# Splitting the opening of a cross-attention layer into token pieces

**Profile.** The page is one execution under the profiler, slowest core; times in us unless marked ns, Lnnn a source line. Parts: engine busy times, 40 slices in busy tenths (PEclk is TensorE's granted clock), DMA queues, the critical chain, the costliest instruction groups (busy, mean ns, idle before and its releaser), DMA issues.

```text
span 1235.4 us, 16581 instructions
## 1 busy us (share of the span) xinstructions
PE 1186.4 (96%) x5948; PEld 915.9 (74%) x5948; DVE 805.8 (65%) x1511; ACT 671.7 (54%) x1562; POOL 419.9 (34%) x515
## 2 busy tenths in 40 slices
PE   8989989999999999899999999999999999999997
PEld 5546546667776777688888888877888888888765
DVE  4457767677766784756666567764565666667856
ACT  2245741577777883355555555643455556556621
POOL 3413434577776762022222232310122222323100
PEclk9999999999999999899999999999999999999998
DMA  8774412875788677221112122212211121210101
GB/s 293 176 176 128 160 67 102 307 198 104 154 210 246 154 143 193 68 59 60 60 46 67 43 66 63 61 51 59 70 59 44 46 66 60 66 63 27 59 1 68
DMA packets 72849, 127.93 MB, mean 104 GB/s; under 512 B 11640, under 2 KB 30968, under 8 KB 70072
## 3 DMA queue, kind: packets, MB, share of 16 engines
q1 hardware_dynamic: 53024, 73.90, 19.6%
q0 software_dynamic: 17296, 48.26, 15.6%
q10 hardware_dynamic: 2448, 4.72, 1.1%
HBM read 150.37 MB, written 26.48 MB: 143 GB/s over the span
## 4 chain that ended last, share of the span: by engine, by line
PE 79%; DVE 7%; DMA 5%; ACT 3%; issue 3%; POOL 1%; SPq 1%; ACTq 0%; POOLq 0%; DVEq 0%
PE bank L466 48%; PE bank L1200 10%; PE bank L1988 7%; PE bank L1964 4%; PE bank L678 2%; DMA moe<-ys,token_out 2%; PE bank L692 2%; PE bank L1260 1%; PE bank L2303 1%; PE bank L644 1%; PE bank L659 1%; PE bank L1221 1%; DMA x<-in_x 1%; DMA q0st<-m0T 1%; DMA q_rows<-q0T_lo 1%
## 5 line engine op out<-in xcount | busy, mean ns | idle before, releaser
L1956 POOL TENSOR_SCALAR p<-p,mx 128x256 f32<-128x256 f32 x256 | 163.2, 654 | 522.4 <-DVE mx L1950 522.4
L1167 DVE TENSOR_TENSOR wf_lo<-wf_raw,wf_hi 128x512 fp32r<-128x512 f32 x188 | 121.6, 689 | 35.7 <-ACT wf_hi L1161 33.4
L1942 ACT ACTIVATE p<-bank,mx 128x256 f32<-128x256 f32 x256 | 118.1, 486 | 10.7 <-DVE mx L1932 10.6
L466 PE MATMUL bank<-xnA_hi,w1q_hi 128*128 128x512 f32 x288 | 118.6, 412 | 3.7 <-DVE xnA_lo L460 3.2
L1161 ACT ACTIVATE wf_hi<-wf_raw 128x512 fp32r<-128x512 f32 x192 | 110.1, 626 | 11.7 <-DMA wf_raw<-in_wffn,weight_row 11.7
L466 PE MATMUL bank<-xnA_hi,w1q_lo 128*128 128x512 f32 x288 | 114.7, 398 | 0.0
L466 PE MATMUL bank<-xnA_lo,w1q_hi 128*128 128x512 f32 x288 | 114.1, 396 | 0.0
L1971 ACT ACTIVATE p1T_hi<-bank 128x512 fp32r<-128x512 f32 x128 | 75.2, 596 | 65.6 <-PE bank L1964 65.6
L1896 ACT ACTIVATE q1T_hi<-bank 128x512 fp32r<-128x512 f32 x64 | 38.3, 598 | 132.4 <-PE bank L466 132.4
L466 PE MATMUL bank<-w1o_hi,a1T_hi 128*128 128x512 f32 x256 | 105.2, 411 | 0.1
L1902 DVE TENSOR_TENSOR q1T_lo<-bank,q1T_hi 128x512 fp32r<-128x512 f32 x64 | 44.2, 691 | 93.3 <-ACT q1T_hi L1896 93.3
(11 more groups left out here) (338 smaller groups left out, 2963.7 us busy)
## 6 DMA issues: line engine op xcount, KB each, us to landing
w_raw<-in_wq SPq DMA_DIRECT2D x64, 256.0 KB, 2.6
w_raw<-in_wo SPq DMA_DIRECT2D x64, 256.0 KB, 2.7
moe<-xn SPq DMA_DIRECT2D x2, 2304.0 KB, 10.9
returned<-moe SPq DMA_DIRECT2D x8, 512.0 KB, 7.2
q0st<-q_rows SPq DMA_DIRECT2D x14, 256.0 KB, 4.5
x<-in_x SPq DMA_DIRECT2D x8, 256.0 KB, 5.3
ctx<-in_ctxT SPq DMA_DIRECT2D x2, 1024.0 KB, 10.2
q_rows<-q0T_hi ACTq DMA_DIRECT2D x8, 256.0 KB
```

The costliest lines, as they stand in the source:

```text
L466: ins = nc.tensor.matmul(ps, a, b, start=(n == 0), stop=(n == len(pairs) - 1))
L1167: nc.vector.tensor_tensor(wf[m % 2][1][:, a, c, :], raw[m % STREAMS][:, a, c, :], wf[m % 2][0][:, a, c, :].bitcast(F32), ALU.subtract).the ...
L1942: ins = nc.scalar.activation(pr1[s % 2][:, h, :], banks.of(("s1", s, n))[:, hh * 2 * P:(hh + 1) * 2 * P], ACT.Exp, bias=m[:, UH + h:UH + h ...
L1956: ins = nc.gpsimd.tensor_scalar(pr1[s % 2][:, h, :], pr1[s % 2][:, h, :], m[:, 3 * UH + h:3 * UH + h + 1], 1.0, ALU.mult, ALU.mult)
```

**Starting point.**

| | us |
|---|---|
| median of 3 runs | 1235.54 |
| lowest, highest | 1235.32, 1237.14 |
| profiled execution | 1236.74 |
| its span | 1235.4 |
| TensorE busy in it | 1186.4 |
| VectorE busy | 805.8 |
| ScalarE busy | 671.7 |
| GpSimd busy | 419.9 |

**Task.**

```python
x = x + _L0_xattn_ref(_layernorm(x, axis=-1), ctx_4096, ctx_4096, ...)
x = x + _L0_ffn_ref(_layernorm(x, axis=-1), ...)
x = x + _L1_xattn_ref(_layernorm(x, axis=-1), ctx_4096, ...)
x = x + _L1_ffn_ref(_layernorm(x, axis=-1), ...)

def _L0_xattn_ref(query, key, value, Wq, bq, Wk, bk, Wv, bv, Wo, bo):
    Q = query @ Wq + bq
    K = key @ Wk + bk
    V = value @ Wv + bv
    ...
    w = jax.nn.softmax(jnp.einsum('bhgqd,bhkd->bhgqk', Q, K) * scale, axis=-1)
    y = jnp.einsum('bhgqk,bhkd->bhgqd', w, V)
    ...
    return y @ Wo + bo
```

**Patch.** Half 0 is treated as three pieces of one, one and two batches, half 1 stays one piece (`PIECES`). Each piece has its own keys and queries, with semaphores that say when it is stored. The high parts are stored by ScalarE's queue and the low parts by SyncE's. Batch 0's tokens and context columns are loaded first. Ahead of the first unit stand pieces 0 and 1 and, of piece 2, the keys and two of four query blocks; the rest of piece 2, all values, half 1's normalisation, keys and queries come among units 0 to 26, half 1's products in steps of two matmuls. The loads and the splitting of the output weights come later, and GpSimd spreads the first two batches' values ahead of them.

```diff
-        QUERY_AT = {KV0 + 2: 1, KV0 + 4: 2, LEAD_S + 5: 3}
-        QUERY_OUT_AT = {3: 0, KV0 + 3: 1, KV0 + 5: 2, LEAD_S + 6: 3}
+        QUERY_AT = {KV0 + 3: (3, 0), KV0 + 5: (3, 1), KV0 + 7: (3, 2), KV0 + 9: (3, 3), 1: (2, 2), 3: (2, 3)}
+        OUT_WEIGHT_AT = {2 * KV0 + 3 + k: k for k in range(KT)}
+        KEYS_AT = {KV0 + 1: 3}
+        STATS1_AT, SQRT1_AT, TURN1_AT = 0, 4, 5
...
+        PIECES = [(0, 0, P), (0, P, 2 * P), (0, 2 * P, HT), (1, 0, HT)]
+        KEYS_STORED = (("st_k", 32), ("st_q3", 32 + 32 * KT), ("st_q0", 32 + 32 * KT), ("st_q1", 32))
+        QUERIES_STORED = (("st_q2", 32 * KT), ("st_q3", 32 + 32 * KT), ("st_q0", 32 + 32 * KT), ("st_q_half1", 32 * KT))
+
+        def keys_out(queue, piece, c):
+            half, first, last = PIECES[piece]
+            queue.dma_start(k_rows[half, :, c, :, first:last],
+                            k0T[half][c][:, first:last].bitcast(F32)).then_inc(S[KEYS_STORED[piece][0]], 16)
...
         def sync_attention0():
             load = nc.sync.dma_start
             load(consts[:, :], A["consts"]).then_inc(S["ld_consts"], 16)
-            for b in range(HB):
-                load(x[:, b, :], A["x"][b]).then_inc(S[f"rows_in{b}"], 16)
-            load(wq[:, :, :], A["wq0"]).then_inc(S["ld_wq0"], 16)
+            load(x[:, 0, :], A["x"][0]).then_inc(S["rows_in0"], 16)
             load(wkv[:, 0], A["wkv0"][:, 0]).then_inc(S["ld_wk0"], 16)
-            load(ctxT[0][:, :, :], A["ctxT"][0]).then_inc(S["ld_ctx00"], 16)
+            load(ctxT[0][:, :, 0:P], A["ctxT"][0, :, :, 0:P]).then_inc(S["ld_wk0"], 16)
             load(bq[:, :], A["bq0"]).then_inc(S["ld_bqk0"], 16)
             load(bk[:, :], A["bk0"]).then_inc(S["ld_bqk0"], 16)
+            load(wq[:, :, :], A["wq0"]).then_inc(S["ld_wq0"], 16)
+            for b in range(1, HB):
+                load(x[:, b, :], A["x"][b]).then_inc(S[f"rows_in{b}"], 16)
+            load(ctxT[0][:, :, P:HT], A["ctxT"][0, :, :, P:HT]).then_inc(S["ld_ctx00"], 16)
...
+            for piece in range(2):
+                keys_lo_out(piece)
+                for m in range(KT):
+                    queries_lo_out(piece, m)
+                keys_in(piece)
+                queries_in(piece)
+                if piece == 0:
+                    for b in range(HB, B):
+                        load(x[:, b, :], A["x"][b]).then_inc(S["ld_x_rest"], 16)
+                    load(ctxT[1][:, :, :], A["ctxT"][1]).then_inc(S["ld_ctx01"], 16)
+            keys_lo_out(2)
             for m in range(KT):
-                if m == 2:
-                    keys_in(0)
-                queries_in(0, slice(m, m + 1))
-            keys_in(1)
-            queries_in(1)
-            maxima(0)
+                queries_lo_out(2, m)
             keys_in(2)
             queries_in(2)
             queries_in(3)
-            sp.wait_ge(S["k0_lo"], 2)
-            keys_out(nc.sync, 1)
+            maxima(0)
+            keys_lo_out(3)
+            queries_lo_out(3, 0)
+            load(bo[:, :], A["bo0"].broadcast_to([P, D])).then_inc(S["ld_wbo0"], 16)
+            load(wo_raw[:, :, :], A["wo0"]).then_inc(S["ld_wbo0"], 16)
+            queries_lo_out(3, 1)
             maxima(1)
+            queries_lo_out(3, 2)
+            queries_lo_out(3, 3)
             keys_in(3)
             maxima(2)
...
-        VALUES_AT = {KV0 - 1: (HB, HB + 1), KV0: (HB + 2,), KV0 + 1: (HB + 3,)}
+        VALUES_AT = {**{HB + k: k for k in range(HB)}, **{3 * KV0 - 1 + k: HB + k for k in range(HB)}}
...
# TensorE
-            for k in range(HB):
+            norm_turn(0, 0, 0)
+            keys(0, 7)
+            for m, n in enumerate((4, 5, 6, 0)):
+                query(0, m, n)
+            for k in range(1, HB):
                 norm_turn(0, k, k)
-            query(0, 0, 4)
-            query(0, 1, 5)
-            keys(0, 7)
-            query(0, 2, 0)
-            query(0, 3, 1)
-            for b, n in enumerate((2, 3, 4, 5)):
-                values(b, n)
-            for k, n in enumerate((7, 2, 3, 4)):
-                norm_turn(1, k, n)
-            keys(1, 5)
-            query(1, 0, 7)
+            keys(1, 7)
+            for m, n in enumerate((4, 5, 6, 0)):
+                query(1, m, n)
+            keys(2, 1)
+            for m, n in enumerate((2, 3)):
+                query(2, m, n)
...
+                if j + 1 in KEYS_AT:
+                    keys(KEYS_AT[j + 1], 5, range(KT // 2))
+                if j in KEYS_AT:
+                    keys(KEYS_AT[j], 5, range(KT // 2, KT))
+                if j < KV0 and j in QUERY_AT:
+                    query(*QUERY_AT[j], 7 if j == 1 else 4)
+                if j > KV0 and j + 1 in QUERY_AT:
+                    query(*QUERY_AT[j + 1], 7, range(KT // 2))
+                if j > KV0 and j in QUERY_AT:
+                    query(*QUERY_AT[j], 7, range(KT // 2, KT))
+                if j in VALUES_AT:
+                    b = VALUES_AT[j]
+                    values(b, VALUES_BANK[b] if b < HB else next(srs))
+                if 0 <= j - TURN1_AT < HB:
+                    norm_turn(1, j - TURN1_AT, (4, 5, 7, 4)[j - TURN1_AT])
...
# ScalarE, query: half 1 overwrites the buffer of pieces 0 to 2
                 if half:
-                    act.wait_ge(S[f"st_q{m}"], 32)
+                    for stored, count in QUERIES_STORED[:3]:
+                        act.wait_ge(S[stored], count)
...
# VectorE
+            dve.wait_ge(S["rows_in0"], 16)
+            norm_stats(0, 0)
+            norm_recip(0, 0, 1)
+            norm_scale(0, 0)
+            for k in range(1, HB):
                 dve.wait_ge(S[f"rows_in{k}"], 16)
                 norm_stats(0, k)
-            norm_recip(0)
-            for k in range(HB):
+            norm_recip(0, 1, HB)
+            for k in range(1, HB):
                 norm_scale(0, k)
+            for piece in range(2):
+                keys(piece)
+                for m in range(KT):
+                    query(piece, m)
+            keys(2)
+            for m in range(2):
+                query(2, m)
...
# GpSimd
+            pool.wait_ge(S["zeroed"], KRING + 5)
+            values_spread(0)
+            values_spread(1)
             for k in range(KT):
                 pool.wait_ge(S["w0_hi"], k + 1)
                 nc.gpsimd.tensor_tensor(wo[1][:, k, :], wo_raw[:, k, :], wo[0][:, k, :].bitcast(F32),
                                         ALU.subtract).then_inc(S["out0_ready"], 1)
-            pool.wait_ge(S["zeroed"], KRING + 5)
-            values_spread(0)
-            values_spread(1)
             out_bias(0)
             out_bias(1)
```

More of the change, by code:

```diff
@@ L404, in norm_stats, with norm_sqrt, norm_recip @@
             nc.vector.bn_aggr(moments[:, b, :], stats[:, b, :]).then_inc(S["moments"], 1)
-        def norm_sqrt(g):
+        def norm_sqrt(g, first=0, last=HB):
             b = norm_tile(g, 0)
             act.wait_ge(S["ld_consts"], 16)
[L409 to L413, removed]
+            act.wait_ge(S["moments"], HB * g + last)
+            nc.scalar.activation(rstd[:, b + first:b + last], moments[:, b + first:b + last, 1], ACT.Sqrt,
+                                 bias=eps).then_inc(S["norm_sqrt"], 1)
+        def norm_recip(g, first=0, last=HB):
             b = norm_tile(g, 0)
-            dve.wait_ge(S["norm_sqrt"], g + 1)
-            vstep.step(nc.vector.reciprocal(rstd[:, b:b + HB], rstd[:, b:b + HB]))
+            dve.wait_ge(S["norm_sqrt"], g + 2 if last == HB else 1)
+            r = rstd[:, b + first:b + last]
+            vstep.step(nc.vector.reciprocal(r, r))
         def norm_place(g, k):
@@ L491, in quarter, with queries_out, piece_of @@
             return slice(n * P, (n + 1) * P)
[L493 to L501, removed]
+        PIECES = [(0, 0, P), (0, P, 2 * P), (0, 2 * P, HT), (1, 0, HT)]
[5 more added lines that the diff above has]
+                            k0T[half][c][:, first:last].bitcast(F32)).then_inc(S[KEYS_STORED[piece][0]], 16)
+        def queries_out(queue, piece, m, c):
+            half, first, last = PIECES[piece]
+            queue.dma_start(q_rows[half, 4 * m:4 * m + 4, :, c, :, first:last].rearrange("n h d t -> (n h) d t"),
+                            q0T[c][:, m, first:last].bitcast(F32)).then_inc(S[QUERIES_STORED[piece][0]], 16)
+        def piece_of(b):
+            return 3 if b >= HB else min(b, 2)
         def maxima_in(queue, b):
@@ L522, in sync_attention0 @@
                      kbd[0][QROWS:QROWS + MROWS, :, :, :].bitcast(F32)).then_inc(S[f"ld_k0{s}"], 16)
[L523 to L527, removed]
             def keys_in(b):
@@ L531, in keys_in @@
                 sp.wait_ge(S["zeroed"], b % KRING + 1)
-                sp.wait_ge(S["st_k"], 32 * (half + 1))
+                stored, count = KEYS_STORED[piece_of(b)]
+                sp.wait_ge(S[stored], count)
                 if b >= KRING:
@@ L541, in keys_in, with queries_in @@
                              S[f"ld_k0{b % KRING}"], 16)
-            def queries_in(b, blocks=slice(0, KT)):
+            def queries_in(b):
```

(207 more changed lines are left out.)

**Estimate beforehand.** The prediction took TensorE to bound the place of the change and summed -5 -1 +1 +1.5 +1 = -2.5 us, reaching the end because the expert stage waits for layer 0: likeliest 1233.0 us, in 1228.0 to 1239.0.

**After the run.** The kernel now needs 1.7% more time.

The changed kernel takes 1258.06 us (1256.31 to 1259.20, 4 runs) against 1235.43 us for the kernel before: ratio 1.0173, 95% interval 1.0156 to 1.0190, 22 us slower. The profiled executions have spans of 1255.0 and 1235.4 us, 19.6 us apart. The last low parts of the rows that feed the gate's second half (`xnB_lo`, which close layer 0's attention) start at 196.63 us after and 177.32 before, so the time is lost ahead of them.

The account below looks back on a forecast made before the run.

Parts of the forecast that it names:

- TensorE bounds the place where the change acts: In 20 to 80 us TensorE sets the pace; its idle time there, nearly 5 us, can be filled.
- The first scores: Batch 0's scores, at 42.41 us in the kernel before, were estimated to start near 26 us.
- The gain of up to 5 us of filled idle time: Up to 80 us, TensorE works on pieces 1 and 2 during batch 0's store and read back: -5 us.
- the gain of near 1 us in front: In front, batch 0's products need one normalised batch and not four: -1 us.
- The small products: Keys and values in 128 columns instead of 512 cost at most some 1 us more over the ten blocks.
- The wait of the first turned scores for the maxima: Batch 0's maxima queue behind three batches' loads, so the first turned scores may wait 1 to 2 us; +1.5 in the sum.
- The forecast's own way to slower: SyncE queue delays batch 1's scores and the maxima 4 us each, bias additions cost 3 more: about 1240 us; slower had 0.25.
- Moved among the first units, where they cost the same: Products ahead of the scores are only moved among the first units, at equal cost; the earlier scores' 16 us are no gain.
- GpSimd's late bias additions: Bias additions start after the late output weights, so the first output product may wait about 2 us; +1 in the sum.

**Why the prediction was wrong.**

**The outcome and its main cause.** The change made the kernel 22 us slower (ratio 1.0173), where 2.5 us faster was forecast. The largest single cause is the order on the SyncE queue: batch 0's maxima, a transfer of 32 KB that the first turned scores need, stood behind piece 2's stores and twelve loads for later batches. They were ready at 47.3 us, issued at 57.8 and used at 65.55. With that one transfer moved ahead of the loads, and nothing else, the kernel took 1249.28 us instead of 1258.06: 7 to 9 of the 22 us (6.7 by the ratios to the kernel before, 8.8 by the medians). By the traces 19.3 us are lost up to the end of layer 0's attention: TensorE idles 12.3 us more there and is busy 7.0 us more.

**The step that failed first: "TensorE bounds the place where the change acts".** It was read from the kernel before, where TensorE idles 0.24 us in 20 to 40 us, and carried over to the kernel after. There the stretch is bound by round trips through DRAM in the program order of one queue: from 31 to 65.5 us the chain of waits has only transfers and SyncE's issues. A test that gave TensorE idle transposes ahead of its waits raised its granted clock of 40 to 60 us from 0.74 to 0.91. Its own work ahead of the turned scores was done 3.3 us earlier, yet the turned scores came no earlier (67.58 us), and the time did not change by anything that can be measured (1256.86 us): TensorE was not the limit there.

**The terms that were mis-sized.** The first scores were put near 26 us; they came at 30.86. The gain of up to 5 us of filled idle time had the wrong sign: in 20 to 80 us TensorE idles 13.0 us, where it idled 4.9. So had the gain of near 1 us in front: in the first 20 us TensorE idles 6.3 us, where it idled 4.2. There batch 1's query products waited 2.68 us for normalised rows that ScalarE made only after it had issued batch 0's stores; no run removed this wait. The small products were put at some 1 us; with each block's rows at the upper clock level they come to an estimated 1.3 us (half 0's queries 15.0 us where they took 14.2, its keys 4.1 where they took 3.6), but batch 1's 32 query matmuls took 5.44 us where batch 0's took 3.81, with the granted clock at 0.66 in 20 to 25 us. The wait of the first turned scores for the maxima was put at 1 to 2 us; it was 4.83 us on TensorE, and removing it returned 7 to 9. The transfer took 7.70 us from issue to landing, with some 1.9 MB of loads issued on the same queue in the 6 us before it; in the kernel before, the same transfer for batch 2 took 2.82 us, with nothing issued on that queue in the 9 us before. The Trainium skill, page "DMA: Bandwidth & Descriptors", section "Queues, rings and completion order", says that each DMA engine takes the descriptors of a queue's ring in the order they were put there; the 7.70 us against 2.82 for the same 32 KB agree with that.

**The forecast's own way to slower named the right queue, and its price was too small.** It had the SyncE queue, with the 2 MB of half 1's loads between pieces 0 and 1, delay batch 1's scores and the maxima by 4 us each, and the bias additions cost 3 us more: about 1240 us, outside the stated range. Its own prices on the forecast of 1233.0 us give some 1242 to 1244. The two waits came near its sizes, 2.65 and 4.83 us, but the kernel lost 22 us. It also put the weight on the wrong loads. With half 1's loads moved to the front alone the kernel took 1256.45 us, no better: they then delayed piece 0, whose scores came 3.3 us later, and the maxima still stood behind the twelve loads. With both moved it took 1246.86 us, and the 2.4 us under the maxima alone are within the noise.

**"Moved among the first units, where they cost the same" probably failed too.** Half 1's normalisation on VectorE was moved with the products, among the maxima of units 0 to 7, where VectorE is busy 4.86 of 5 us (35 to 40 us). With it put back ahead of the units, on top of the two moves on the queue, the ratio to the kernel before fell from 1.0092 to 1.0050, 5 us (2.2 by the medians). The intervals (1.0075 to 1.0110 and 1.0027 to 1.0074) just part. With half 1's query products on other banks and later as well, the same move changed the ratio only from 1.0097 to 1.0081, within the noise.

**GpSimd's late bias additions** were forecast to make the first output product wait about 2 us. In the changed kernel that wait is hidden behind the others; where those were removed it showed at 2.4 to 3.4 us, near the forecast. Moving the additions to the front took the wait away and did not change the time (1244.68 us); in that run a wait of 2.5 us ahead of batch 3's first scores and one of 1.6 us for later maxima stood in its place.

**What stays open.** With the queue order and the normalisation put right the kernel still took 1244.70 us, a ratio of 1.0050, 6 to 7.5 us over the kernel before. Query products with other banks and another place did not return it, nor did the bias additions. What these runs still show is a wait of 3.0 to 5.3 us of the first scores for batch 0's round trip through DRAM, 2.8 us for the normalised rows behind ScalarE's store issues, and a granted clock of 0.83 in 20 to 40 us (1.00 in the kernel before). No run removed one of these three, or held the clock up behind a wait, so how the rest divides among them is not shown. That the opening in small pieces holds the rest was not tried by undoing it.

**What to carry to other kernels.**

Before an early start is bought with more, smaller round trips, follow what each engine's queue must issue in order: a small transfer that the next step needs belongs ahead of the large loads for later steps. Moving bulk loads to the front can just hand the delay to the first round trip, as here (1256.45 us). That TensorE bounds a stretch before a change says nothing of the same stretch after it, and each moved step (normalisation, bias, loads) can open a wait of its own. A wait found in a trace need not be worth its length: here removing the largest, 4.83 us, returned 7 to 9 us, and removing those for a bank and for GpSimd returned nothing that can be measured.

**What was not expected of the hardware.**

A transfer of 32 KB took 7.70 us from issue to landing behind 1.9 MB on its queue, and 2.82 us where the queue had been quiet. Work at the lower of TensorE's two clock levels took nearly twice as long: four matmuls of half 1's keys, 512 columns each, took 3.62 us with the granted clock at 0.50, and 1.88 us in the run with idle transposes, where it stood at 1.00. Yet holding the clock up ahead of a wait was worth nothing, because the wait's end was set by a transfer, and the clock fell behind it all the same (0.74 in 60 to 80 us).
